# Identity transposes into unused PSUM banks ahead of the first tokens and behind the last router

## The chip, the core and the metric

The kernel runs on one core of a Trainium2 chip. The time is that of the device in microseconds, from launch to end, as the median of several runs. The core has TensorE (PE) for matmuls, with weight loads shown apart as PEld, VectorE (DVE), ScalarE (ACT), GpSimd (POOL), and SyncE (SP), which issues the DMAs. TensorE's clock is granted at one of two levels, 1.2 or 2.4 GHz; the profile gives it as a share of 2.4 GHz.

## The reference

One layer of a Perceiver: 4 batches of 64 tokens of 256 features, in three residual parts, each behind a layer norm.

```
x = x + xattn(layernorm(x), ctx_512)   # 16 heads of 64, 1024 context rows of 128 features, softmax, Wo, bo
x = x + attn(layernorm(x), k, v)       # 2048 learned keys and values; scores / norm * sqrt(2048), exact gelu
x = x + moe(layernorm(x))              # router softmax over 8 experts; each expert takes its top 17 tokens
                                       # of a batch: gelu(tok @ w1 + b1) @ w2 + b2, times the gate, scattered back
```

## The kernel before

The 256 tokens stand as two tiles of 128 (`j` = 0, 1), one token in each partition. Every engine has a program of its own, written out by hand, and they meet at semaphores only: PE does its instructions in the order of the code, and a `wait_ge` in front of one holds everything behind it. A float32 value that needs more than one float16 is split into a high part (ScalarE writes it) and a low part (VectorE or GpSimd writes it), and the product takes three float16 matmuls.

The stages on PE are these. First `xn` (the normalised tokens) is turned (L516), then the two halves of `wk` (L535), the queries are made in float32 (L522, `queries`), the first context block is turned (L503, `turn_ctx`), and the query is multiplied into the key weights (L528). Then 32 score tiles follow (L561, `scores`), with `attend` six tiles behind (L597); `attend(g)` reads probabilities that a DMA has transposed (SP, L339) or that PE has turned (L503). The attention's output is projected (L615, L626). The bank of learned keys follows (L647), the gelu's result is turned (L655, `turn_bank`) and multiplied with the values (L662). At last the mixture of experts: `turn_x2(j)` (L669) turns the tokens, `router(j)` (L674) makes the logits, VectorE, ScalarE and GpSimd make the softmax, `spread_prob(j)` (L680) spreads each token's probabilities over its batch in PSUM, VectorE compares and counts them into a rank (L1153, L1161), `positions(j)` (L1165) turns the ranks into a 0/1 matrix `own`, and `gather(j)` (L688) picks the tokens of each slot with it. `expert_up` (L708) and `expert_down` (L735) run the experts.

Two waits of PE matter here. At the start PE waits for the constants, which are the identity `ident` that GpSimd writes (L382, L383), and then for `normed`, that is for VectorE's normalised tokens (L1052), which need the load of `x`, the statistics (L1042 to L1046) and GpSimd's power (L378):

```
pe.wait_ge(consts, 1)
pe.wait_ge(normed, NJ)
```

`queries(0)` needs ScalarE's copy of the turned tokens (L857, `xT_ok`). Around the last router, `router(1)` is followed by `gather(0)`, which waits for `own_ok` (VectorE's `positions(0)`) and for `xn_lo` (GpSimd, L483). `gather(0)` writes all four banks of row 0 of PSUM, `gather(1)` those of row 1. `spread_prob(1)`, the first halves of `expert_up(0)` and `expert_up(1)` stand between `gather(0)` and `gather(1)`. PE transposes through a matmul with the identity: one of a 128x128 float32 tile is one matmul record, and a float32 matmul proper is two records.

Of the kernel before, what the change touches and what calls it, by code (L numbers as in the profile page):

```python
# [11 lines left out]
P = 128  # L12
# [12 lines left out]
def perceiver_kernel(nc, x, ctx_in, wq, wk, wv, wo, bo, bank_k, bank_v, router_w, w1, b1, w2, b2, out):  # L25
# [4 lines left out]
    H = INNER // HD  # L30
    NBANK = bank_k.shape[0]
    E, _, HID = w1.shape
    CAP = int(SEQ * 2.0 / E) + 1
    TOK = B * SEQ
# [13 lines left out]
    with ExitStack() as stack:  # L48
        def sb(name, shape, dt=F32):
            return stack.enter_context(nc.sbuf_tensor(name, shape, dt))  # L50
# [22 lines left out]
        ident = sb("ident", [P, P])  # L73
# [85 lines left out]
        def bank(r, n, width=BANK):  # L159
            return ps[:, r, n * BANK:n * BANK + width]  # L160
# [335 lines left out]
        def _(pe):  # L496
# [3 lines left out]
            def turn(u, blocks):  # L500
                free_unit(u)
                for dst, src, idn in blocks:
                    mm = pe.transpose(dst, src, idn)  # L503
                mm.then_inc(turned, 1)
            def turn_pair(u, sources):
                for half in range(2):
                    turn(u + half, [(bank(1, half)[:, n * P:(n + 1) * P], src, ident[:, :])
                                    for n, src in enumerate(sources[half])])
            def turn_ctx(u):
                pe.wait_ge(ctx_ld[0], 16)  # L510
                turn_pair(u, [[ctx_in32[:, 0, c] for c in range(4 * half, 4 * half + 4)] for half in range(2)])
            pe.wait_ge(consts, 1)
            pe.wait_ge(normed, NJ)
            for c in range(DC):
                for j in range(NJ):
# [25 lines left out]
            queries(0, bank(0, 0))  # L541
            turn_wk(1)
            turn_ctx(0)
            pe.wait_ge(wkT_act, 1)
            pe.wait_ge(q_act, 1)
# [120 lines left out]
            def turn_x2(j):  # L666
                pe.wait_ge(x2_ok, j + 1)
                for c in range(DC):
                    mm = pe.transpose(bank(j, 1)[:, c * P:(c + 1) * P], x2[:, j, c * P:(c + 1) * P], ident[:, :])  # L669
                mm.then_inc(x2T_ps, 1)  # L670
            def router(j):
                pe.wait_ge(x2T_act if j else x2T_dve, 1)
                for c in range(DC):
                    mm = pe.matmul(bank(j, 1)[:, D:D + E], xT[:, c, j * P:(j + 1) * P], rwT[:, c, :],  # L674
                                   start=(c == 0), stop=(c == DC - 1))
                mm.then_inc(logit_ps, 1)
            def spread_prob(j, hs=range(2)):
                for h in hs:
                    pe.wait_ge(spread_ok if j else spread_pool, h + 1)
                    pe.matmul(bank(j, 2 + h, EH * SEQ), same_batch[:, :],  # L680
                              spread_in[j][:, h * EH:(h + 1) * EH].rearrange("p e t -> p (e t)"),
                              start=True, stop=True).then_inc(spread_ps, 1)
            def gather(j):
                pe.wait_ge(own_ok, j + 1)
                pe.wait_ge(xn_lo, j + 1)
                for c in range(DC):
                    for w in range(2):
                        mm = pe.matmul(bank(j, 2 * c + w)[:, 0:E * SLOTS], xn_split[:, w, j, c * P:(c + 1) * P],  # L688
                                       own[:, j, :, j * SLOTS:(j + 1) * SLOTS],
                                       start=True, stop=True)  # L690
                        mm.then_inc(gather_ps, 1)
# [131 lines left out]
            spread_prob(0, [1])  # L823
            turn_x2(1)
            router(1)
            gather(0)
            spread_prob(1)
            expert_up(0, slice(0, SLOTS))
# [475 lines left out]
```

## Time and profile before

| | us |
|---|---|
| median of 3 runs (lowest, highest) | 223.14 (222.76, 224.01) |
| the profiled execution, its own time | 223.03 |
| its span, first to last instruction | 221.2 |
| PE busy | 206.6 (93%) |
| ACT / DVE / POOL busy | 143.4 / 124.2 / 120.8 |
| mean granted TensorE clock | 0.989 |

The span is the distance from the first to the last instruction of the core; 1.8 us of the execution's time lie around it. The chain of waits is followed back from the last instruction: at each step to what released it, or to the instruction before it on its engine. In the slices of the page each digit is a tenth.

### The profile page before, as it was taken

What the parts mean: (1) busy time and instruction counts of PE and PEld (TensorE: products, weight loads), DVE (VectorE), ACT (ScalarE), POOL (GpSimd) and SP (SyncE); (2) the same over time, 40 slices, a digit from 0 to 9 for tenths busy, and PEclk for the clock granted to TensorE, in tenths of its full rate; (3) what the DMA queues carried; (4) which work ended last, traced back from release to release, by engine and by line L of the source; (5) the groups of instructions that cost most, each with busy time, mean ns of one, the idle gap of its engine ahead of it and who ended that gap; (6) DMA issues with size and microseconds to landing.
All of it is one profiled execution on the core that took longest, in us unless ns stands there. A gap on an engine that the chain in (4) does not pass through costs nothing.

```text
span 221.2 us, 5276 instructions
## 1 busy us (share of the span) xinstructions
PE 206.6 (93%) x2159; PEld 157.1 (71%) x2159; DVE 124.2 (56%) x232; ACT 143.4 (65%) x248; POOL 120.8 (55%) x96
## 2 busy tenths in 40 slices
PE   0799989999999999999999999999887899999994
PEld 0675546778777778787788779865866877777762
DVE  2257786667657485436696502521659666666502
ACT  2257789978988789766477776515656876665320
POOL 2026659999999999996816993340443011111110
PEclk9999999999999999999999999999997999999998
DMA  6999999899999798899539999964000049963001
GB/s 187 325 401 431 357 197 198 181 180 134 193 178 185 136 200 162 153 136 231 103 90 387 357 215 183 382 222 184 0 1 3 3 142 347 325 201 135 3 0 47
DMA packets 68209, 41.44 MB, mean 187 GB/s; under 512 B 54605, under 2 KB 64533, under 8 KB 67861
## 3 DMA queue, kind: packets, MB, share of 16 engines
q1 hardware_dynamic: 68184, 41.10, 74.2%
q8 instruction: 17, 0.28, 0.5%
q14 instruction: 8, 0.06, 0.1%
HBM read 27.21 MB, written 0.26 MB: 124 GB/s over the span
## 4 chain that ended last, share of the span: by engine, by line
PE 87%; DVE 3%; issue 3%; ACT 3%; POOL 2%; POOLq 0%; DVEq 0%; ACTq 0%
PE ps L597 19%; PE ps L561 18%; PE ps L735 13%; PE ps L708 6%; PE ps L503 5%; PE ps L647 5%; PE ps L522 4%; PE ps L662 3%; PE ps L528 2%; PE ps L615 2%; PE ps L626 2%; PE ps L582 2%; PE ps L655 1%; PE ps L746 1%; POOL region_a L454 1%
## 5 line engine op out<-in xcount | busy, mean ns | idle before, releaser
L1175 DVE TENSOR_REDUCE nmax<-ps 128x1 f32<-128x1024 f32 x32 | 39.2, 1224 | 26.0 <-PE ps L561 26.0
L597 PE MATMUL ps<-region_t,region_c 128*128 128x128 f16 x768 | 47.6, 219 | 0.0
L561 PE MATMUL ps<-region_x,region_q 128*128 128x512 f16 x192 | 46.5, 379 | 1.0 <-ACT region_p L898 1.0
L597 PEld LDWEIGHTS ps<-region_t,region_c 128*128 128x128 f16 x768 | 45.3, 98 | 3.0
L898 ACT ACTIVATE region_p<-ps,nbias 128x1024 f32<-128x1024 f32 x32 | 35.9, 1121 | 14.1 <-DVE nbias L1177 14.1
L420 POOL TENSOR_TENSOR region<-region_p,region 128x1024 f16<-128x1024 f32 x19 | 40.3, 2132 | 5.3 <-ACT region L883 4.8
L561 PEld LDWEIGHTS ps<-region_x,region_q 128*128 128x128 f16 x192 | 17.5, 98 | 18.0 <-issue 1.9
L1034 DVE TENSOR_TENSOR region_t<-ps,region_t 128x512 f16<-128x512 f32 x34 | 22.1, 686 | 7.7 <-ACT region_t L848 5.0
L493 POOL TENSOR_TENSOR region_t<-region_t 68x256 f16<-68x256 f32 x7 | 4.7, 671 | 39.1 <-ACT region_t L974 39.1
L883 ACT CAST region<-region_p 128x1024 f16<-128x1024 f32 x18 | 18.8, 1046 | 0.5
L848 ACT CAST region_t<-ps 128x512 f16<-128x512 f32 x26 | 13.9, 588 | 7.0 <-PE ps L503 7.0
L503 PEld LDWEIGHTS ps<-ident,region_p 128*128 128x128 f32 x104 | 12.0, 140 | 2.4
L503 PE MATMUL ps<-ident,region_p 128*128 128x128 f32 x104 | 13.6, 274 | 0.0
L390 POOL TENSOR_TENSOR region_c<-ctx_in,region_c 128x1024 f16<-128x1024 f32 x4 | 8.5, 2132 | 6.8 <-ACT region_c L851 6.7
L662 PE MATMUL ps<-region_v,region_t 128*128 128x256 f16 x96 | 11.6, 272 | 0.6 <-DVE region_t L1034 0.6
L427 POOL TENSOR_SCALAR region_k<-region_k 128x1024 f32<-128x1024 f32 x4 | 11.1, 2777 | 0.0
L1250 DVE SCALAR_TENSOR_TENSOR region_t<-ps,b1T 128x272 f32<-128x272 f32 x16 | 7.1, 442 | 6.8 <-PE ps L708 6.7
L662 PEld LDWEIGHTS ps<-region_v,region_t 128*128 128x128 f16 x96 | 9.3, 98 | 2.1 <-issue 0.6
L1272 DVE SCALAR_TENSOR_TENSOR region_t<-ps,slot_prob,region_p 68x256 f32<-68x256 f32 x8 | 3.8, 480 | 12.3 <-PE ps L735 12.3
L647 PE MATMUL ps<-region,wk_sb 128*128 128x512 f16 x48 | 10.7, 379 | 0.0
L522 PE MATMUL ps<-xT,region_a 128*128 128x256 f32 x32 | 9.3, 442 | 0.0
L1017 ACT CAST region<-ps 68x256 f16<-68x256 f32 x7 | 2.5, 363 | 10.1 <-PE ps L746 10.1
(177 smaller groups left out, 363.6 us busy)
## 6 DMA issues: line engine op xcount, KB each, us to landing
region<-in_L_ffn_w_dram SPq DMA_DIRECT2D x4, 1024.0 KB, 7.7
region_k<-in_L_ffn_w_dram SPq DMA_DIRECT2D x4, 1024.0 KB, 9.5
region_q<-in_L_ffn_w_dram SPq DMA_DIRECT2D x4, 1024.0 KB, 11.5
region_c<-in_L_ffn_w_dram SPq DMA_DIRECT2D x4, 1024.0 KB, 7.8
ctx_in<-in_ctx_dram SPq DMA_DIRECT2D x4, 512.0 KB, 7.4
region_k<-in_L_attn_v_dram SPq DMA_DIRECT2D x1, 2048.0 KB, 15.9
region<-in_L_attn_k_dram SPq DMA_DIRECT2D x1, 2048.0 KB, 18.3
region_a<-in_L_xattn_Wq_dram SPq DMA_DIRECT2D x2, 512.0 KB, 5.5
```

The costliest lines, as they stand in the source:

```text
L420: pool.tensor_tensor(staged[:, slot(key), 1], src, staged[:, slot(key), 0], ALU.subtract).then_inc(part_lo, 1)
L503: mm = pe.transpose(dst, src, idn)
L522: mm = pe.matmul(dst[:, (mm_ % 2) * TOK:(mm_ % 2 + 1) * TOK], wq_sb[:, c, mm_ * P:(mm_ + 1) * P], xT[:, c, :], start=(c == 0), stop=(c == ...
L561: mm = pe.matmul(score_ps(g)[:, half * BANK:(half + 1) * BANK], qt[:, qw, b, 2 * t:2 * t + 2, :], ctxT[:, b % 2, cw, half * BANK:(half + 1 ...
L597: mm = pe.matmul(bank(1, PV)[:, q * P:(q + 1) * P], ctx_sb[:, b, cw, c], pT[:, g % TURNED, pw, c, :], start=(c == 0 and cw + pw == 0), sto ...
L647: mm = pe.matmul(bank(j, n), xT_split[:, xw, c, j * P:(j + 1) * P], kT[:, n, kw, c, :], start=(c == 0 and xw + kw == 0), stop=(c == DC - 1 ...
L662: mm = pe.matmul(bank(j, 0)[:, 0:D], actT[:, aw, j, i, :], v_split[:, vw, i * D:(i + 1) * D], start=(i == 0 and aw + vw == 0), stop=(i == ...
L735: mm = pe.matmul(result_ps(e), h_act[:, e % 2, m, :], w2_sb[e % RING][:, m, :], start=(m == 0), stop=(m == HC - 1))
L883: act.copy(staged[:, slot(key), 0], src).then_inc(part_hi, 1)
L898: act.activation(probs[:, g % 3, :], score_ps(g), ACT.Exp, bias=nbias[:, g:g + 1], accum_out=den[:, g:g + 1]).then_inc(exped, 1)
L1034: return dve.tensor_tensor(dst, src, hi, ALU.subtract)
L1175: dve.tensor_reduce(nmax[:, g:g + 1], score_ps(g), AX.X, ALU.max, negate=True).then_inc(nmax_ok, 1)
```

## The change

A helper `keep_clock(n, dst)` issues n transposes of the identity by the identity into the first 128 columns of a PSUM bank. It has no wait and gives no semaphore, and nothing reads what it writes. It is called twice: 20 transposes into bank (1,1) between the wait for the identity and the wait for the normalised tokens, and 8 into bank (0,0) behind `router(1)`, ahead of `gather(0)`'s waits. Later work overwrites both places. Lines behind the first insertion move down by 4, those behind the second by 5.

```diff
@@ -509,7 +509,11 @@
             def turn_ctx(u):
                 pe.wait_ge(ctx_ld[0], 16)
                 turn_pair(u, [[ctx_in32[:, 0, c] for c in range(4 * half, 4 * half + 4)] for half in range(2)])
+            def keep_clock(n, dst):
+                for _ in range(n):
+                    pe.transpose(dst[:, 0:P], ident[:, :], ident[:, :])
             pe.wait_ge(consts, 1)
+            keep_clock(20, bank(1, 1))
             pe.wait_ge(normed, NJ)
             for c in range(DC):
                 for j in range(NJ):
@@ -823,6 +827,7 @@
             spread_prob(0, [1])
             turn_x2(1)
             router(1)
+            keep_clock(8, bank(0, 0))
             gather(0)
             spread_prob(1)
             expert_up(0, slice(0, SLOTS))
```

PE's order at the start of the program before: `xn` are the tokens, `wk_sb` the key weights, `xT` and `region_a` the turned tokens and the query weights.

```order
L516 MATMUL ps<-ident,xn 128x128 x4
L535 MATMUL ps<-ident,wk_sb 128x128 x4
L522 MATMUL ps<-xT,region_a 128x256 x4
L535 MATMUL ps<-ident,wk_sb 128x128 x4
L503 MATMUL ps<-ident,ctx_in 128x128 x8
```

And now:

```order
L514 MATMUL ps<-ident 128x128 x20
L520 MATMUL ps<-ident,xn 128x128 x4
L539 MATMUL ps<-ident,wk_sb 128x128 x4
L526 MATMUL ps<-xT,region_a 128x256 x4
L539 MATMUL ps<-ident,wk_sb 128x128 x4
L503 MATMUL ps<-ident,ctx_in 128x128 x8
```

Twenty matmuls that need the identity alone stand ahead of the first that needs tokens; the rest keeps its order.

PE's order around the last router before: `x_sb` holds the tokens of the third part, `rwT,xT` the router, `region,region_t` the gather, `same_batch` the spreading, L708 the first halves of two experts.

```order
L662 MATMUL ps<-region_v,region_t 128x256 x12
L680 MATMUL ps<-region_w,same_batch 128x256
L669 MATMUL ps<-ident,x_sb 128x128 x2
L674 MATMUL ps<-rwT,xT 128x8 x2
L688 MATMUL ps<-region,region_t 128x272 x4
L680 MATMUL ps<-region_p,same_batch 128x256 x2
L708 MATMUL ps<-region,region_x 128x34 x48
L708 MATMUL ps<-region,region_a 128x34 x48
```

And now:

```order
L666 MATMUL ps<-region_v,region_t 128x256 x12
L684 MATMUL ps<-region_w,same_batch 128x256
L673 MATMUL ps<-ident,x_sb 128x128 x2
L678 MATMUL ps<-rwT,xT 128x8 x2
L514 MATMUL ps<-ident 128x128 x8
L692 MATMUL ps<-region,region_t 128x272 x4
L684 MATMUL ps<-region_p,same_batch 128x256 x2
L712 MATMUL ps<-region,region_x 128x34 x48
L712 MATMUL ps<-region,region_a 128x34 x48
```

Eight matmuls without a wait stand between the router's last matmul and the first of the gather. No other engine's order changes.

## Rows read from the trace of the kernel before

**Rows 1.** The page: clock by slices of 5.5 us; the chain by engine.
```profile
PEclk9999999999999999999999999999997999999998
...
PE 87%; DVE 3%; issue 3%; ACT 3%; POOL 2%; POOLq 0%; DVEq 0%; ACTq 0%
```
**Rows 2.** The chain in order of time, the start: start us, us, what.
```profile
1.50 0.29 POOL ident L383
...
6.79 1.09 PE ps L516 x4
...
12.42 0.87 PE ps L503 x8
...
33.62 1.46 PE ps L561 x6
```
**Rows 3.** Durations by line (L516, L503): ns min/median/max, first and last start.
```profile
L516 PE MATMUL ps<-ident,xn x4: 421/421/448, 6.8 to 7.5; 128*128 128x128 f32 x4
...
L503 PE MATMUL ps<-ident,ctx_in x8: 272/272/273, 12.3 to 13.0; 128*128 128x128 f32 x8
```
**Rows 4.** Stretches: length, busy us of PE, PEld, DVE, ACT, POOL; clock; DMA.
```profile
8.00:10.00 2.00, 2.00 (x7) 1.51 (x6) 0.89 (x3) 1.09 (x2) 0.00 (x0) 1.00 0.96 294
```
**Rows 5.** Timeline, 0 to 18 us: start us, us, engine, line, operation [idle before].
```profile
1.76 0.46 SPq L313 DMA_DIRECT2D wk_sb<-in_L_xattn_Wk_dram  x1
...
7.92 0.59 ACT L857 COPY xT<-ps 128x512 f32<-128x512 f32 x1 [5.91 <-PE ps L516]
...
8.65 3.33 PE L522 MATMUL ps<-xT,region_a 128*128 128x256 f32 x8
...
11.82 0.60 PE L535 MATMUL ps<-ident,wk_sb 128*128 128x128 f32 x4
...
14.29 1.99 PE L522 MATMUL ps<-xT,region_a 128*128 128x256 f32 x8
...
16.12 1.46 PE L561 MATMUL ps<-region_x,region_q 128*128 128x512 f16 x6
```
**Rows 6.** DMA issues of two stretches: count, KB each, median us to landing.
```profile
wk_sb<-in_L_xattn_Wk_dram SPq DMA_DIRECT2D x1, 512.0 KB, 5.5
...
region_t<-region SPq DMA_TRANSPOSE x1, 7.3
```
**Rows 7.** Timeline, 22 to 36 us: the first DMA transposes and the first attend.
```profile
23.61 9.94 SPq L339 DMA_TRANSPOSE region_t<-region  x3
...
35.35 1.50 PE L597 MATMUL ps<-region_t,region_c 128*128 128x128 f16 x24
```
**Rows 8.** Stretches around the routers, columns as in rows 4.
```profile
154.80:156.60 1.80, 1.76 (x14) 1.48 (x14) 1.34 (x5) 1.63 (x4) 0.55 (x1) 1.00 0.00 0
...
165.00:166.10 1.10, 0.64 (x5) 0.52 (x4) 0.69 (x3) 0.37 (x1) 0.62 (x2) 1.00 0.00 0
166.10:167.40 1.30, 0.00 (x1) 0.00 (x0) 1.19 (x5) 0.45 (x2) 1.09 (x3) 1.00 0.00 0
...
168.40:169.40 1.00, 1.00 (x4) 0.67 (x3) 1.00 (x4) 0.60 (x3) 0.00 (x0) 0.52 0.00 0
```
**Rows 9.** Timeline, 167 to 171 us: the gather and VectorE's positions of tile 1.
```profile
167.41 0.65 PE L688 MATMUL ps<-region,region_t 128*128 128x272 f16 x4 [1.31 <-DVE region L1165]
...
170.95 0.44 DVE L1165 TENSOR_TENSOR region<-slot_no,rank 128x272 f16<-128x272 f32 x1
```
**Rows 10.** The chain in order of time, 162 to 175 us.
```profile
162.09 0.45 PE ps L680 x2
...
168.07 1.62 PE ps L680 x4
169.69 2.66 PE ps L708 x96
...
173.58 1.37 PE ps L708 x48
```
**Rows 11.** PE's groups of 154.7 to 158.2 us: busy us, mean ns.
```profile
L655 PE MATMUL ps<-ident,region_t 128*128 128x128 f32 x8 | 1.2, 281 | 0.0
```

## The prediction

> **What bounds the kernel now.** I began with the page's busy shares and the row of its chain of waits: PE holds 87% of the chain [rows 1], so a microsecond that PE saves on the chain is a microsecond of the span unless another engine or a load stands ready to take its place. Then the clock row by slices: the granted clock has its only dip in slice 31, around 166 to 171 us [rows 1]. Then the two places that the change touches, first in the chain, then by stretches, then instruction by instruction.
>
> At the start, the identity matrix is ready at 1.50 + 0.29 = 1.79 us and PE's first instruction runs at 6.79 us [rows 2]: PE could have worked for 5.0 us, and it is idle. What it then does is slow. The four transposes of L516 take 1.09 us, 0.27 each, in the chain, where eight of L503 five microseconds later take 0.87, or 0.109 each [rows 2]; one transpose has a duration of 421 ns at L516 and 272 at L503 [rows 3]. The clock column reads 1.00 there [rows 4], but the record holds no entry yet, and durations decide: PE began at 1.2 GHz. L522 shows the same: from its first matmul to the next line's first, 11.82 - 8.65 = 3.17 us, and for the same eight instructions later 16.12 - 14.29 = 1.83 [rows 5]. If half speed doubles the time, 2 x (3.17 - 1.83) = 2.7 us of the first run were at the low clock, so the rise came near 8.65 + 2.7 = 11.3 us (an estimate).
>
> Around the last router, PE is busy 0.64 us of 165.0 to 166.1 and 0.00 us of the next 1.3; one microsecond after it has begun again, in 168.4 to 169.4, the granted clock is 0.52, that is 1.2 GHz [rows 8]. What waits there is `gather(0)`, held until 167.41 by VectorE's L1165 [rows 9].
>
> **The change part by part: the first filler.** It adds 20 transposes of a 128x128 float32 identity. The nearest row for one is L516's 0.27 us each with the pipe's end included; the issue rate behind it is about half of a single one's 421 ns, 0.21 us [rows 3]. Twenty cost 4.2 us if all run at the low clock, and begin at about 1.84, so they end near 6.1 to 6.3. The cover is the wait until 6.79, with 0.5 us to spare; so the cost is nothing. Without that cover they would cost what reaches beyond 6.79. The bounds of one: 0.109 us (L503's pace [rows 2]), so 2.2 us in all, and 0.42 us if load and matmul did not overlap, so 8.4 us in all and 3.5 us of delay. I take 0.21: L516 is the same instruction, in the same state of the clock, with the same identity as an operand.
>
> What it may bring is the higher clock for the real work from 6.79 on. The four transposes of L516 then end near 6.79 + 3 x 0.109 + 0.272 = 7.39 (three steps and one whole duration, as L503 has them) against 7.88. ScalarE's copy L857 (7.92, 0.59 us [rows 5]) follows at 7.43 to 8.02, and L522 starts at 8.14 instead of 8.65: 0.5 us gained. Then L522 takes 1.83 and not 3.17: 1.34 gained. Together 1.84 us, and no more, since from 12.4 on PE is at full pace anyway. Bounds: nothing, and 2.3 us, half of the 4.5 us between 6.79 and the rise.
>
> What is late next? `wk_sb` is issued at 1.76 and lands 5.5 us later, at 7.26 [rows 5, 6]; its transposes would be reached at 7.23, so 0.03 us may be lost, inside the wait for L857. For the other early loads I have no more than that PE waits for none of them now. Later the first DMA transpose is issued at 23.61 and lands 7.3 us after, at 30.9 [rows 6, 7], and `attend(0)`, its first reader, runs at 35.35 [rows 7]. Moved up by 1.84 us the reader stands at 33.5, still 2.6 us behind a landing that does not move at all. The one place before that where PE leaves the chain is ScalarE's exponential ahead of 33.62 [rows 2]; it hangs on PE's own scores and moves with them. Of the 1.84 us I carry 1.8.
>
> **The second filler.** It adds 8 transposes into bank (0,0) behind `router(1)`. At 0.109 us they take 0.87 plus a pipe end, so from about 166.1 to 167.1, under the 1.3 us in which PE does nothing [rows 8]. Cost nothing while the clock is high; at 0.21 us each they take 1.7 and `gather(0)` comes 0.4 us late. Nothing but `gather(0)` and the matmuls of PE are queued behind them; VectorE and ScalarE wait for `gather(0)` alone.
>
> The gain is the dip. `spread_prob(1)` (L680, four instructions) takes 1.62 us in it, and two of them at 2.4 GHz take 0.45, so four 0.9 [rows 10]: 0.72 to 0.75 us. The 96 small matmuls of L708 take 2.66 us in the chain, mostly at 1.2 GHz [rows 10], 0.028 each; with 34 columns each (0.028 us is 34 columns at 1.2 GHz) a higher clock might help, but the 48 of them at 173.58, at full clock, take 1.37 [rows 10], the same pace. I count nothing for them. What is late next is `positions(1)` on VectorE, 170.95 + 0.44 = 171.39 [rows 9]; `gather(1)` runs at 169.69 + 2.66 = 172.35 and would be reached at 171.6, so the new wait does not bind. I take 0.7 us, between 0 and 0.9.
>
> **The sum.** The profiled execution took 223.03 us with a span of 221.2. 223.03 - 1.8 - 0.7 = 220.5. The median of the runs is 223.14, 0.11 more, so 220.6 by the median. One trace does not tell whether the clock rises at the same distance from PE's first work in every execution, so part of the first gain may be missing in some: I take 0.2 off and forecast 220.8.
>
> **Rivals.** *Transposes do not lift the clock.* Then both fillers run in time that is idle anyway and nothing changes: 223.1. For it: the one stretch of transposes at the low clock, L516 and the first of L535, ends with the clock still low: L522 begins at half pace behind it. Against it: from 154.8 to 156.6 PE was busy 1.76 us of 1.8 [rows 8], 1.2 us of it with the eight transposes of L655 [rows 11], and the clock stayed high behind it. That is weak evidence, since matmuls of L662 followed. The Trainium skill, "TensorE: Matmul & The Clock Gate", Part 4 (PE-mode transpose), says that the full clock does not engage for transposes, which do not count as PE being busy in the same way; by it the time would be 223.1, and by the pattern of rows 8 and 11 it would be 220.8; of the high clock being held through those transposes the trace speaks against the rule, of the clock being lifted by them it shows nothing.
>
> *The clock rises early and falls again.* At 2.4 GHz the twenty end sooner, near 5.4 if the rise is at 4.6 (13 done at 0.21, seven more at 0.109), and PE is then idle for 1.4 us, as it was for 1.3 us before the dip at 168.4 [rows 8]. If the clock falls at about 8 us, L516 and L535 keep their gain (0.5 us at L522's start) and L522 runs at 1.2 GHz as before. With the second filler's 0.7 that is 223.1 - 1.2 = 221.9. For it: the same pattern of work, pause, a little work stood ahead of the fall. Against it: there PE had another gap just before.
>
> *The fillers get in the way: slower.* One mechanism: on PE what stands in front must end first. If one identity transpose costs over 5.0 / 20 = 0.25 us at the low clock, the first filler still runs when the tokens arrive. At 0.27 it ends at 7.2, 0.4 us late; at 0.42 it is 3.5 us late. If the clock is low at the router too, the second adds 0.4 to 0.9. 223.1 + 0.8 = 223.9 at 0.27; up to 227.5 at 0.42. For it: 0.27 is what the chain gives per instruction of L516. Against it: that figure holds the end of the pipe once for only four of them, and eight of L503 come out at 0.109.
>
> **How the numbers follow.** Forecast (both lift the clock and it holds): 0.48. Early fall: 0.13. No lift: 0.29. Slower: 0.10. The forecast's own range is 220.1 to 221.7; taking in the fall and the no-lift case the range is 220.1 to 223.4, which leaves out the slower case and the corner below. A difference of 0.5%, 1.1 us, is about the least that a measurement of this kernel can tell from no change. Faster by more: the forecast's 0.48 and a third of the early falls, 0.52. Within: no lift, the rest of the early falls and the mild end of the slower case, 0.40. Slower by more: 0.08.
>
> **What would show it.** In the profile after: twenty transposes from about 1.85 us, the first ones 0.21 us apart; the clock's rise before 6.8; L516's transposes 272 ns long and L522 beginning near 8.1 and taking 1.83 us; the first scores (L561) at 14.3 in place of 16.1, and `attend(0)` near 33.5. Around the router: eight transposes ending before `gather(0)`, whose distance from `router(1)` is unchanged; no dip in the clock behind it, and L680's four in 0.9 us. I am wrong if L516 still shows 421 ns, if the clock's dip stays, or if `gather(0)` waits for PE's own fillers.

## The result, and the profile after

| us | before | after |
|---|---|---|
| median of 8 runs each (lowest, highest) | 223.12 (222.76, 224.01) | 221.67 (221.06, 222.23) |
| the profiled execution, its own time | 223.03 | 221.17 |
| its span | 221.2 | 219.4 |
| mean granted clock | 0.989 | 0.997 |

The ratio is 0.993, 95% interval 0.9908 to 0.9952. The change made the kernel 1.45 us faster by the medians and 1.86 us by the two profiled executions. The forecast was 2.3, that is 220.8. The eight executions of the changed kernel stand in two groups, 221.06 to 221.38 and 221.96 to 222.23; the profiled one is of the first. One of the eight has a mean granted clock of 0.992, so a dip of the clock is not gone from every execution.

The page of the changed kernel, the clock by slices and the chain by engine. These answer to [rows 1]: the dip in slice 31 is gone, and PE holds 81% of the chain, not 87%, with SPq and DMA in it for the first time.

```profile
PEclk9999999999999999999999999999999999999998
...
PE 81%; DVE 4%; issue 3%; ACT 3%; POOL 3%; SPq 2%; DMA 2%; POOLq 0%; DVEq 0%; ACTq 0%
```

Durations by line of the changed kernel (L520 was L516). They answer to [rows 3]: the tokens' transposes are now 272 ns long, as L503's are, while the twenty fillers at the start (L514) still have 421 (the 273 of its row are the eight behind the router).

```profile
L520 PE MATMUL ps<-ident,xn x4: 272/272/333, 6.8 to 7.2; 128*128 128x128 f32 x4
...
L514 PE MATMUL ps<-ident x28: 273/421/476, 1.8 to 165.5; 128*128 128x128 f32 x28
```

The timeline of the changed kernel, to compare with [rows 5, 7]: start, us, engine, line, operation, idle before.

```profile
1.85 4.53 PE L514 MATMUL ps<-ident 128*128 128x128 f32 x20 [1.85 <-POOL ident L383]
...
7.49 0.59 ACT L862 COPY xT<-ps 128x512 f32<-128x512 f32 x1 [5.47 <-PE ps L520]
...
8.22 1.97 PE L526 MATMUL ps<-xT,region_a 128*128 128x256 f32 x8
...
14.32 1.46 PE L565 MATMUL ps<-region_x,region_q 128*128 128x512 f16 x6
...
33.55 1.50 PE L601 MATMUL ps<-region_t,region_c 128*128 128x128 f16 x24
...
38.15 1.47 PE L565 MATMUL ps<-region_x,region_q 128*128 128x512 f16 x6 [0.37 <-DMA region_x<-region_c]
```

The twenty end at 6.38, before the tokens at 6.79. The queries (L526) begin at 8.22 and not 8.65, the first scores (L565) at 14.32 and not 16.12: 1.80 us gained. The trace's own record of the granted clock agrees: its first entry, the rise to 2.4 GHz, stands at 6.59 us behind the span's start here and at 11.43 in the kernel before. `attend(0)` (L601) is still 1.80 us earlier. Then comes a wait that the kernel before did not have, for a DMA into `region_x`, the turned context.

The chain of the changed kernel, 26 to 40 us, shows what that wait hangs on.

```profile
26.56 2.14 POOL region L420
...
28.79 1.99 SPq L339
...
30.83 2.61 SPq L339
...
33.48 4.62 DMA region_x<-region_c
38.10 0.05 issue
38.15 1.47 PE ps L565 x6
```

(The chain puts the issue at 28.79 down to GpSimd's L420 of tile 2, which ends at 28.70. By the code that issue needs the low part of tile 1 only, and this is ready at 24.16; SyncE was still held by the issue before it, from 21.82 to 28.74.)

SyncE issues three DMA transposes of probabilities and then that of context block 1 (L335), which lands at 38.10; `scores(8)`, the first of batch 1, starts at 38.15. In the kernel before, the same transpose (timeline and DMA issues, 34 to 40 us) was issued at 34.60 and landed 4.2 us later, at 38.8, and its reader came at 39.41:

```profile
29.01 4.55 SPq L339 DMA_TRANSPOSE region_t<-region  x2
...
34.60 1.69 SPq L335 DMA_TRANSPOSE region_x<-region_c  x1
...
region_x<-region_c SPq DMA_TRANSPOSE x1, 4.2
...
39.41 0.81 PE L561 MATMUL ps<-region_x,region_q 128*128 128x512 f16 x3
```

So 0.6 us was free there. PE came 1.8 us sooner and the landing only 0.7. In the kernel before, the issue at 34.60 waited 1.0 us for GpSimd, which ends the low part of that context (L390) at 34.58. Now that part is ready at 32.78, 1.8 us sooner, but SyncE is still issuing the third transpose until 33.44 and comes to the context's at 33.48. That is 1.12 us sooner instead of 1.8, and the flight is 4.6 us instead of 4.2. GpSimd's two rows, before and after, in the timelines:

```profile
32.45 2.13 POOL L390 TENSOR_TENSOR region_c<-ctx_in,region_c 128x1024 f16<-128x1024 f32 x1 [1.96 <-ACT region_c L851]
...
30.65 2.13 POOL L390 TENSOR_TENSOR region_c<-ctx_in,region_c 128x1024 f16<-128x1024 f32 x1 [1.97 <-ACT region_c L856]
```

SyncE was late because of its first issue: the first of the three transposes went out 1.8 us sooner (21.82 against 23.61), but SyncE got to the second at 28.79, where it had been 29.01. The first one's issue held it for 6.9 us instead of 5.3. Behind that stands the load of context block 2, issued earlier (18.28 against 20.08) but landing 10.6 us later instead of 9.0, so at the same 29 us; that it is the queue of large loads that holds both is argued from this and from s_k_late below, and not shown. `scores(8)` is 1.26 us earlier than before, and this holds from there on: `scores(16)` 1.26, `gather(0)` 1.21.

Around the router, stretches of the changed kernel (length, busy us of PE, PEld, DVE, ACT, POOL, clock, DMA), to compare with [rows 8], and its chain, to compare with [rows 10]:

```profile
164.90:166.15 1.25, 0.91 (x8) 0.67 (x7) 1.16 (x5) 0.45 (x2) 1.08 (x3) 1.00 0.00 0
166.20:167.20 1.00, 1.00 (x6) 0.62 (x7) 0.96 (x4) 0.67 (x3) 0.00 (x0) 1.00 0.00 0
```
```profile
166.85 1.07 PE ps L684 x4
167.93 2.57 PE ps L712 x96
```

The two gathers of the changed kernel, in its timeline:

```profile
166.20 0.65 PE L692 MATMUL ps<-region,region_t 128*128 128x272 f16 x4 [0.39 <-DVE region L1170]
...
170.34 0.64 PE L692 MATMUL ps<-region,region_t 128*128 128x272 f16 x4
```

The eight fill the gap, the gather still waits for VectorE and not for them, and the clock stays at 1.00; L684's four (L680 before) take 1.07 us and not 1.62, and L712's 96 (L708 before) 2.57 and not 2.66. From one gather to the next it is 4.14 us (166.20 to 170.34) against 4.79 (167.41 to 172.20): 0.65 us gained. 1.21 + 0.65 = 1.86, the whole difference of the two executions.

### The profile page after: what moved, and what is told of

It reads as the page before. It is cut to its first block, busy times and chain, and to the rows that moved or that the text cites. A ratio compares the mean times of both kernels' runs of the same rounds, so it can differ in the third digit from the quotient of the medians.

```text
span 219.4 us, 5331 instructions
## 1 busy us (share of the span) xinstructions
PE 209.7 (96%) x2187; PEld 159.7 (73%) x2187; DVE 124.1 (57%) x232; ACT 143.4 (65%) x248; POOL 120.7 (55%) x96
## 4 chain that ended last, share of the span: by engine, by line
PE 81%; DVE 4%; issue 3%; ACT 3%; POOL 3%; SPq 2%; DMA 2%; POOLq 0%; DVEq 0%; ACTq 0%
PE ps L601 18%; PE ps L565 16%; PE ps L739 13%; PE ps L712 6%; PE ps L503 5%; PE ps L651 5%; PE ps L666 3%; PE ps L526 3%; SPq L339 2%; DMA region_x<-region_c 2%; PE ps L619 2%; PE ps L630 2%; PE ps L586 1%; PE ps L659 1%; PE ps L750 1%
## 5 line engine op out<-in xcount | busy, mean ns | idle before, releaser
L565 PE MATMUL ps<-region_x,region_q 128*128 128x512 f16 x192 | 46.5, 379 | 1.4 <-ACT region_p L903 1.0
L601 PE MATMUL ps<-region_t,region_c 128*128 128x128 f16 x768 | 47.6, 219 | 0.0
L601 PEld LDWEIGHTS ps<-region_t,region_c 128*128 128x128 f16 x768 | 45.3, 98 | 3.0
L420 POOL TENSOR_TENSOR region<-region_p,region 128x1024 f16<-128x1024 f32 x19 | 40.4, 2133 | 5.8 <-ACT region L888 5.3
L565 PEld LDWEIGHTS ps<-region_x,region_q 128*128 128x128 f16 x192 | 17.4, 98 | 18.5 <-issue 1.9
L503 PEld LDWEIGHTS ps<-ident,region_p 128*128 128x128 f32 x104 | 12.0, 140 | 2.4
L503 PE MATMUL ps<-ident,region_p 128*128 128x128 f32 x104 | 13.6, 274 | 0.0
L390 POOL TENSOR_TENSOR region_c<-ctx_in,region_c 128x1024 f16<-128x1024 f32 x4 | 8.5, 2134 | 4.6 <-ACT region_c L856 4.6
L450 POOL TENSOR_SCALAR region<-region 128x1024 f32<-128x1024 f32 x2 | 5.5, 2776 | 6.5 <-DMA region<-in_L_ffn_w_dram 6.5
```

The source lines that it names most:

```text
L420: pool.tensor_tensor(staged[:, slot(key), 1], src, staged[:, slot(key), 0], ALU.subtract).then_inc(part_lo, 1)
L565: mm = pe.matmul(score_ps(g)[:, half * BANK:(half + 1) * BANK], qt[:, qw, b, 2 * t:2 * t + 2, :], ctxT[:, b % 2, cw, half * BANK:(half + 1 ...
L601: mm = pe.matmul(bank(1, PV)[:, q * P:(q + 1) * P], ctx_sb[:, b, cw, c], pT[:, g % TURNED, pw, c, :], start=(c == 0 and cw + pw == 0), sto ...
```

## The experiments

All were run with stand-ins: each of the 26 DMA transposes is replaced by two plain copies in the same queue, between the same tiles. The transposition is left out and the attention's values are misplaced; the instructions of every engine stay. For four of the edits with the DMA transposes themselves (the first filler alone, the second alone, the context first, the keys late) there are no times, so all that follows is shown on stand-ins. "Low clock" counts executions whose mean granted clock is below 0.9935: a dip like that of [rows 8] takes about 0.008 off the mean, what comes behind the last matmul up to 0.004. Ratios are against the kernel before on the same chip. The first scores are read from each profiled timeline, and "clock up" is the first entry of that trace's record of the granted clock, in us from the span's start (one execution each).

| kernel | median us (runs) | ratio, 95% interval | clock up | first scores | low clock |
|---|---|---|---|---|---|
| s_before | 223.00 (12) | 0.9996, 0.9981 to 1.0011 | 12.68 | 17.06 | 12 of 12 |
| s_before_ctx_first | 223.20 (12) | 1.0004, 0.9986 to 1.0022 | 12.83 | 16.79 | 10 of 12 |
| s_start_only | 222.48 (12) | 0.9957, 0.9931 to 0.9984 | 5.05 | 14.61 | 9 of 12 |
| s_router_only | 222.31 (12) | 0.9960, 0.9944 to 0.9975 | 12.34 | 16.61 | 1 of 12 |
| s_both | 221.40 (6) | 0.9917, 0.9892 to 0.9941 | 6.55 | 14.13 | 2 of 6 |
| s_both_again | 220.85 (6) | 0.9895, 0.9877 to 0.9912 | 7.80 | 14.67 | 0 of 6 |
| s_matmul | 220.89 (6) | 0.9913, 0.9886 to 0.9941 | 6.73 | 14.24 | 0 of 6 |
| s_filler12 | 222.40 (8) | 0.9967, 0.9947 to 0.9986 | 10.92 | 15.81 | 2 of 8 |
| s_filler40 | 221.53 (6) | 0.9936, 0.9916 to 0.9955 | 6.36 | 15.92 | 0 of 6 |
| s_ctx_first | 220.62 (4) | 0.9882, 0.9865 to 0.9898 | 6.09 | 14.45 | 0 of 4 |
| s_k_late | 222.12 (5) | 0.9947, 0.9933 to 0.9961 | 7.76 | 14.70 | 0 of 5 |
| s_before_k_late | 225.19 (8) | 1.0078, 1.0046 to 1.0111 | 10.89 | 15.88 | 5 of 8 |

In every profile with 20 or 40 transposes at the start the clock is up at 5.05 to 7.80 us, and in every one without a first filler at 10.89 to 12.83 (the kernel before: 11.43). So the rise moves from execution to execution on both sides, and the first scores with it.

**s_before, the base.** The edit, in `turn_staged` (in `turn_context` likewise; counts of the two semaphores doubled):

```diff
-                sp.dma_start_transpose(dst, staged[:, slot(key)].rearrange("p w k -> p (w k)")).then_inc(part_turned[slot(key)], 16)
+                src = staged[:, slot(key)].rearrange("p w k -> p (w k)").rearrange("p (c w t) -> p w c t", w=2, t=P)
+                for w in range(2):
+                    sp.dma_start(dst[:, 8 * w:8 * w + 8], src[:, w]).then_inc(part_turned[slot(key)], 16)
```

> The base of a family with stand-ins: the kernel before, with each of its 26 DMA transposes replaced by two plain copies in the same queue, from the same tile to the same tile, 2048 packets of 256 bytes together as the transpose has them. What it leaves out is the transposition, so attention and bank work on misplaced values; every engine's instructions stay. All theories: the start (up to the first scores at 16.1 us) and the router stage are those of the kernel before, with the dip of the clock behind the router. The total is 221 to 225 us, by what a copy costs against a transpose.

It took 223.00 us, ratio 0.9996: the family stands for the kernel in its time. Its first scores came late, at 17.06 instead of 16.1, since `wk_sb` landed later in that execution (the queries begin at 9.41 and not 8.65) and the clock rose later (12.68 and not 11.43).

**s_both.** The whole change on this base.

> The changed kernel with the same stand-ins. Theory A (1.8 us are gained at the start, 0.65 at the router, and 0.6 of the first part is lost to a DMA transpose of context block 1 that lands at a fixed time): if the copies land sooner than the transposes, nothing is lost and it is 2.4 us faster than s_before; if they land as late, 1.8 us. PE's idle ahead of the first scores of batch 1 tells which. Rival C (what is lost lies elsewhere, not at a DMA): 1.5 to 1.8 us faster than s_before without any wait for a DMA in PE's row.

1.6 us faster than s_before by the medians of one chip. The wait is there, in the timeline, as theory A has it and rival C has not:

```profile
38.21 1.47 PE L568 MATMUL ps<-region_x,region_q 128*128 128x512 f16 x6 [0.63 <-DMA region_x<-region_c]
```

The two copies land 4.5 us after their issues (median), the transpose of the changed kernel 4.6. Run again as s_both_again, on another chip, no such wait appeared: `scores(8)` came at 37.96, 2.63 us behind `scores(7)`, and the median was 220.85, 2.35 us below the kernel before on that chip (223.20).

**s_start_only.** `- keep_clock(8, bank(0, 0))`

> The first filler alone (20 transposes of the identity), with the stand-ins. Theory A (the filler lifts the clock): the first scores at 14.3 us in place of 16.1 and the dip of the clock behind the router as before: 1.2 to 1.8 us faster than s_before, by what the DMAs let through. Rival B (the change lives from the second filler): no more than 0.3 us faster than s_before.

Its timeline and two stretches around the router:

```profile
1.84 3.94 PE L517 MATMUL ps<-ident 128*128 128x128 f32 x20 [1.84 <-POOL ident L386]
...
39.58 1.47 PE L568 MATMUL ps<-region_x,region_q 128*128 128x512 f16 x6 [1.52 <-DMA region_x<-region_c]
```
```profile
166.30:167.50 1.20, 0.00 (x0) 0.00 (x0) 1.13 (x5) 0.45 (x2) 1.05 (x3) 1.00 0.00 0
168.80:170.00 1.20, 1.20 (x24) 0.82 (x23) 1.20 (x5) 0.57 (x3) 0.00 (x0) 0.54 0.00 0
```

The twenty took 3.94 us here and not 4.53: the clock rose while they ran. The first scores are at 14.61, but PE waits 1.52 us for the context, and 0.52 us is left by the medians (222.48 against 223.00). The executions lie between 221.09 and 223.54. Theory A holds for the start and the dip; its 1.2 to 1.8 us do not. In the profiled executions the wait explains it: at the first scores 2.45 us are gained over s_before (14.61 against 17.06), at `scores(8)` 0.77 (39.58 against 40.35), and at the end 0.79. Alone, the two fillers are worth 0.52 and 0.69 us by the medians, together 1.6 (s_both); why the sum falls 0.4 short is open, and the spread of this wait could hold it. Rival B is not excluded by the median alone; the first scores exclude it.

**s_router_only.** `- keep_clock(20, bank(1, 1))`

> The eight transposes behind the last router alone, with the stand-ins. Theory A: the start as in s_before, no dip behind the router, the gather of tile 1 4.1 us after that of tile 0 in place of 4.8: 0.65 us faster than s_before. Rival B (the dip was missing by where the clock's changes happen to fall, not by the filler): the dip stays, and the time is that of s_before.

```profile
168.00:169.00 1.00, 1.00 (x6) 0.61 (x5) 1.00 (x3) 0.78 (x3) 0.00 (x0) 1.00 0.00 0
```

No dip, the gathers 4.14 us apart (4.50 in s_before's profile, 4.79 in that of the kernel before), 0.69 us faster than s_before: theory A. Low clock in 1 of 12 executions against 12 of 12. Over all kernels of the table it is 36 of 44 without the second filler and 5 of 53 with it. So rival B, chance, is out as the cause of the difference, though a dip can be missing by chance: s_before_ctx_first has no filler, and its profiled execution has no dip and 4.15 us between the gathers.

**s_ctx_first.** SyncE issues the context's transfer ahead of tile 2's:

```diff
             for g in range(TILES):
+                if g == 2:
+                    turn_context(1)
                 if g in dma_tiles:
...
-                if g in ctx_at:
+                if g in ctx_at and g != 3:
                     turn_context(ctx_at[g])
```

> s_both, with SyncE issuing the stand-in of context block 1 ahead of that of the probabilities of tile 2. In s_both PE waits 0.63 us for it before the first scores of batch 1 at 38.21; its issue began at 32.61, behind tile 2's at 30.41 to 32.4. Theory A (this copy decides): GpSimd's low part is ready near 32.6, so the copy cannot start much sooner, but it no longer shares the queue with tile 2's: 0.1 to 0.4 us gained, 221.1. Rival C (order in the queue changes nothing, or tile 2's copy is now late for attend(2)): 221.4 to 221.8.

The timeline, SyncE and PE:

```profile
32.93 1.31 SPq L337 DMA_DIRECT2D region_x<-region_c  x2
...
37.74 1.46 PE L570 MATMUL ps<-region_x,region_q 128*128 128x512 f16 x6
```

PE no longer waits: the scores of tile 8 come 2.63 us behind those of tile 7, as in the kernel before (2.63) and not as in the changed one (3.17). 220.62 us, and all four executions lie within 220.51 to 220.79. The two copies are issued at 32.93, no sooner than s_both's at 32.61, but they land after 3.3 us and not 4.5. Against s_both, whose executions spread over 220.60 to 221.68, that is 0.8 us by the medians; against s_both_again it is 0.2, and there the wait was gone without this edit. The three ran on three chips. So this run shows what the kernel takes when PE does not wait; that the move of the issue is what took the wait away is likely but not shown.

**s_before_ctx_first.** The same move without the fillers.

> Neither filler, with context block 1's stand-in issued ahead of that of tile 2: the base for s_ctx_first, which was 0.8 us faster than s_both. Theory A (that move pays only because the first filler has brought PE's scores forward to where they wait for this copy): PE waits for no copy in s_before, so the move is worth 0.0 to 0.1 us: 222.9 to 223.1. Rival D (the move pays by itself): 222.2.

223.20, ratio 1.0004: worth nothing, as theory A has it and rival D has not. The transfer is a bound only once PE's scores have moved up.

**s_k_late.** The keys' load in four pieces, after the first transfers:

```diff
-            sp.dma_start(k_sb, bank_k.rearrange("(p i) d -> p i d", i=NB)).then_inc(k_in, 16)
...
+                if g in (4, 5, 7, 8):
+                    n = (4, 5, 7, 8).index(g)
+                    sp.dma_start(k_sb[:, 4 * n:4 * n + 4], bank_k_v[:, 4 * n:4 * n + 4]).then_inc(k_in, 16)
...
-                    act.wait_ge(k_in, 16)
+                    act.wait_ge(k_in, 64)
```

> s_both, with the 2 MB load of the learned keys taken from the start and issued in four pieces of 512 KB behind the stand-ins of tiles 4, 5, 7 and 8. Theory A (the loads of fixed length in the queue hold the copies back, and eat the gain of the earlier start): SyncE's issue of the first copies no longer takes 7 us, context block 1 lands before 37.5, PE's wait of 0.63 us goes, and 0.5 to 0.8 us are gained: 220.8. Rival C (the pieces delay later copies as much): PE waits at tiles 4 to 8 instead, 221.4 to 223.

Half of A came true: `scores(8)` at 37.99 without a wait (s_both_again had none either, with the keys loaded at the start). The issues of the first six copies, begun at 22.19, took 8.21 us; with the keys' load at the start they took 9.89 (s_both_again), 10.79 (s_both) and 11.58 (s_start_only). This speaks for the load as what holds SyncE. Then it lost more than that, in the waits of 38 to 92 us (engine, line, waited for: us in total, times, longest):

```profile
ACT region L894 <- DMA region<-in_L_attn_k_dram: 3.1, 1, 3.1
```

ScalarE, which splits the keys, stood 3.1 us until the last piece had landed, and the exponentials queued behind it; `scores(24)` came at 89.47 against 88.49. Neither theory had named this wait. 222.12, 0.7 us slower than s_both and 1.5 slower than s_ctx_first, its neighbour on the same chip.

**s_before_k_late.** The same without fillers.

> The same move of the keys' load without either filler, on s_before. Theory A: PE does not wait for a copy in s_before, so there is nothing to gain: 222.8 to 223.1. Rival D (the late load is worth something by itself, and what s_k_late gains has nothing to do with the fillers): as much faster than s_before as s_k_late is than s_both.

225.19, 2.2 us slower than s_before, with a wait of ScalarE for the same load (2.4 us) and 1.2 us of PE's for VectorE at `attend`. Theory A expected no change. Its profiled execution also has a longer dip than s_before's (mean granted clock 0.983 against 0.990). Why it loses three times what s_k_late loses against s_both is open.

**s_filler12.** `keep_clock(12, bank(1, 1))`

> s_both with 12 transposes at the start in place of 20. They run from 1.85 to about 4.6 us, and PE then waits 2.0 us for the tokens. Theory A (what lifts the clock is work that PE has done shortly before, so a short filler with a pause behind it does it less surely): in some executions the clock is up at the tokens, in others it rises only at 8 to 11 us as without a filler: the median between s_both and s_router_only, 221.8 to 222.2, and a wider spread. Rival E (any filler does it): as s_both, 221.4. Rival F (none of it helps): as s_router_only, 222.3.

```profile
1.85 2.82 PE L517 MATMUL ps<-ident 128*128 128x128 f32 x12 [1.85 <-POOL ident L386]
6.66 1.12 PE L523 MATMUL ps<-ident,xn 128*128 128x128 f32 x4 [1.98 <-DVE xn L1060]
...
8.54 3.14 PE L529 MATMUL ps<-xT,region_a 128*128 128x256 f32 x8
```

In the profiled execution the twelve did nothing: the tokens' four take 1.12 us and the queries 3.14, the pace of 1.2 GHz; the clock is up at 10.92, no sooner than without a filler. The median, 222.40, is s_router_only's (222.31). Rival F fits the median, rival E is out, and A's "between the two" does not show. Twelve are both shorter than twenty and followed by a longer pause; this run does not tell which of the two made them useless.

**s_filler40.** `keep_clock(40, bank(1, 1))`

> s_both with 40 transposes at the start in place of 20. With 17 to 22 of them at the low pace of 0.213 us and the rest at 0.107, they end near 8.1 to 8.5 us, and the tokens' transposes begin 1.5 to 1.8 us later than at 6.6. Theory A (what stands in front on PE must end first, and the first scores of batch 1 wait for a copy that does not move): the first scores come at 15.7 to 16.0 and not 14.1, but of these 1.6 us the wait for context block 1 takes up 0.6: 0.9 to 1.1 us slower than s_both, 222.4. Rival C (no part of it is taken up): 1.6 us slower, 223.0.

```profile
8.45 0.60 PE L523 MATMUL ps<-ident,xn 128*128 128x128 f32 x4
```

The tokens' transposes wait for the filler and start 1.85 us later than in s_both. `scores(8)` comes at 39.21, 1.00 us behind s_both's, without a wait for the copy: in the profiled executions theory A is right (222.24 against 221.19). By the medians it is 0.1 us behind s_both and 0.7 behind s_both_again, less than expected. It is still 0.8 us ahead of s_router_only, whose first scores came 0.69 us later (16.61 against 15.92).

**s_matmul.** Fillers of half as many matmuls proper:

```diff
-                for _ in range(n):
-                    pe.transpose(dst[:, 0:P], ident[:, :], ident[:, :])
+                for _ in range(n // 2):
+                    pe.matmul(dst[:, 0:P], ident[:, :], ident[:, :], start=True, stop=True)
```

> s_both with matmuls proper as fillers: 10 float32 matmuls of the identity by the identity in place of 20 transposes, and 4 in place of 8 (each is two records, so as many records as before, of the same length). Theory A (transposes lift the clock as matmuls do): the rise between 4.6 and 7.6 us, the tokens' transposes at 272 ns each, 221.4 as s_both. Rival G (transposes count for less, so that matmuls lift the clock earlier or more often): fewer executions with a clock of 0.992, 0.2 to 0.4 us faster than s_both.

220.89 beside s_both_again's 220.85, the clock up at 6.73 and the first scores at 14.24: theory A. `scores(8)` waited 0.21 us for the context here. Transposes of the identity and matmuls by it lift the clock alike. Rival G's gain is not there.

**s_both_again.**

> s_both once more, beside these three on the same chip, as their base: 220.6 to 221.7, median 221.4. Theory A (its spread comes from the landing of context block 1 and from executions with a dip): executions with a clock of 0.996 or more and those with 0.992 lie apart by 0.5 us or more.

220.63 to 221.01. No execution had a low clock, so the expected split did not come up. In its timeline the tokens' transposes and the queries read so:

```profile
6.68 1.11 PE L523 MATMUL ps<-ident,xn 128*128 128x128 f32 x4 [0.30 <-DVE xn L1060]
...
8.57 1.97 PE L529 MATMUL ps<-xT,region_a 128*128 128x256 f32 x8 [0.27 <-ACT xT L865]
```

The clock is up only at 7.80, so the tokens' transposes still took 1.11 us behind the twenty, and the queries ran at full pace; s_k_late's profile shows the same (7.76, 1.12 us). The first filler therefore does not lift the clock before the tokens in every execution; what it lifts it for each time is the queries.

## Why the prediction was right, and where it was too large

*The first filler costs nothing.* Right in every profile with twenty: 0.213 us from start to start at the low pace, the end at 6.38 against a forecast of 6.1 to 6.3, and the tokens at 6.79 as before. s_filler40 shows what it costs without that cover.

*It lifts the clock.* Right: L520 at 272 ns behind a stretch in which PE had run nothing but transposes. The rival that transposes do not lift the clock had 0.29 and is refuted, and with it, for float32 transposes of this kind, the rule in the Trainium skill, "TensorE: Matmul & The Clock Gate", Part 4 (PE-mode transpose), that the full clock does not engage for transposes: the trace disagrees, 421 ns at 1.2 GHz inside the filler and 272 behind it. In s_start_only the rise falls among the twenty themselves, at 5.05, and s_matmul finds no difference to matmuls.

*1.84 us at the start.* Right: 1.80 us at the first scores. L526 began at 8.22, where 8.14 was forecast, since `wk_sb`'s transposes (L539) began at 7.49 and not 7.23: PE waited 0.28 us there for the load, to which the prediction gave 0.03 us and called it hidden. The estimate that the rise stood near 11.3 before was close to the 11.43 of the clock's record.

*"Of the 1.84 us I carry 1.8": this step failed.* The measured carry is 1.26 us in the profiled execution. The cover that I checked was the probabilities' transpose (2.6 us to spare, and `attend(0)` did keep its 1.80 us). The context's transpose, behind it in the same queue, had 0.6 us to spare, and I had not looked at it. "For the other early loads" named loads alone; a transfer that is issued on a wait, behind others, was the one that counted. Where the profile has no such wait, the forecast's gain comes out: s_both_again is 2.35 us faster than the kernel before on its chip and s_ctx_first 2.54; and s_before_ctx_first shows that the transfer bounds nothing without the filler. The wait differs between executions: 0.37 us (the changed kernel), 0.63 (s_both), 1.52 (s_start_only), 0.21 (s_matmul) and 0 (s_both_again). That fits the medians' 1.45 being less than the profiles' 1.86, and the changed kernel's two clusters, 221.06 to 221.38 and 221.96 to 222.23; those of the second cluster have no profile, so this is argued and not shown. When the clock rises differs too (5.05 to 7.80 us with twenty), and could be part of it.

*The 0.2 us taken off.* The reason given, that the rise need not keep its distance from PE's first work, is borne out, but on both sides: 10.89 to 12.83 us without a first filler. The measured 221.67 stands at the very edge of the forecast's own range (220.1 to 221.7), and what brought it there is the wait above and not this term.

*The second filler: 0.7.* Right: 0.65 in the profile, 0.69 for s_router_only. The two terms in it were off the opposite ways, which is luck: L684's four gained 0.55 us and not 0.72 (1.07 us and not 0.9), and the 96 small matmuls, counted as nothing, gained 0.09. The bound that I named behind it, VectorE's `positions(1)` (170.17 in the changed kernel), was close: `gather(1)` starts at 170.34.

*The clock rises early and falls again.* It did not happen in any profiled execution, not even where the rise came so early (s_start_only) that PE paused for 0.92 us behind the filler. How long a pause the clock outlasts there was not tried.

*The fillers get in the way.* Not at 20. At 40 they hold the tokens up by 1.85 us, and what is left is less than with 20, but still more than with none (221.53 against s_router_only's 222.31).

## What to carry to other kernels

A wait of PE for something that is not PE's own can be filled with work that needs only a constant, if that work ends before the wait does: it costs nothing and can buy the higher clock for what follows. Make it as long as the wait allows: 12 transposes with 2.0 us of pause behind them bought nothing, 20 with 0.2 to 0.9 us of pause did. Whether the length or the pause decided is not shown. When such a gain moves an engine up by some 2 us, ask of every transfer that it reads in the next 30 us how long it had been there, and above all of those issued by a queue that is itself held up: the first without enough cover takes part of the gain.

## What was not expected of the hardware

Plain copies in 256-byte pieces cost the kernel what DMA transposes of the same tiles do: 223.00 against 223.03 us, with 3.3 us (s_before) and 4.5 us (s_both) from issue to landing for those of context block 1, against 4.2 and 4.6 for its transpose in the kernels before and after.

Executions of the kernel before without the dip behind the router are not faster than those with it (medians of 223.22 and 223.04 us over 13 and 48 executions beside the experiments). None of them has a profile. The one profile without filler and without dip is that of s_before_ctx_first: its clock was up at 12.83 and its first scores came at 16.79, 0.67 us later than [rows 5] have them, so what it saved at the router it had lost at the start. Whether the two always go together was not tried.
